# Cross-attention and mixture of experts: probabilities turned in 32x32 blocks on VectorE, context products on four 32-row tiles

## What was changed

TensorE's turns of the probabilities, with their two PSUM banks, go. VectorE turns the tiles in 32x32 blocks from SBUF to SBUF (`turn_probs`), one instruction of 512 columns for r = 0 and two for r = 1; the blocks land with 32 keys of a batch in each quarter of the partitions. The high part is copied by ScalarE and the low part subtracted by VectorE from there (three each a group, where there were four). The context products become 32 rows deep, four batches side by side on four row tiles: one block of keys for r = 0, two for r = 1, so 12 + 24 products of 512 columns a group in place of 24 of 64 rows. The unused half of the r = 0 tile is no longer kept. The context is loaded and split as 128x256 in place of 128x512. The order of work on all engines is rewritten as one frame a group, the row maxima, sums and inverses have buffers for each tile, the PSUM banks are dealt out anew, and the first part of the experts' stage has its own buffers for output and second layer norm.

```diff
-        turned = bank[0:2]
-        key_bank = [bank[2], bank[6], bank[2], bank[3], bank[4], bank[2], bank[6], bank[5]]
-        pv_bank = [bank[0:2], bank[3:5], bank[0:2], bank[3:5]]
-        last_turned = [bank[2], bank[5]]
-        last_pv_bank = [bank[4:6], [bank[0], bank[2]], [bank[1], bank[3]], bank[4:6]]
+        key_bank = [bank[4], bank[6], bank[0], bank[0], bank[1], bank[2], bank[4], bank[6]]
+        pv_bank = [bank[0:4], bank[1:5]]
+        last_score_bank = [bank[4], bank[6]]
+        last_pv_bank = [[bank[3], bank[0], bank[1], bank[2]], bank[3:7]]
...
+        hid_hi = sb("hid_hi", [P, 6, QT], F32R)
+        hid_lo = sb("hid_lo", [P, 6, QT], F32R)
+        pt_raw = sb("pt_raw", [P, 3, QT])
         probs = sb("probs", [P, 2, HEADS, SEQ])
-        craw = sb("craw", [P, 2, 4, P])
-        c_hi = sb("c_hi", [P, 2, 4, P], F32R)
-        c_lo = sb("c_lo", [P, 2, 4, P], F32R)
+        craw = sb("craw", [P, 2, 2, P])
+        c_hi = sb("c_hi", [P, 2, 2, P], F32R)
+        c_lo = sb("c_lo", [P, 2, 2, P], F32R)
...
+        pt_hi, pt_lo = hid_hi[:, 0:3], hid_lo[:, 0:3]
...
         def probs_part(r, half):
 
             if r == 0:
-                return probs[:, 0, :, 0:HALF], slice(0, HEADS)
+                return probs[:, 0].rearrange("p h k -> p (h k)")[:, 0:HEADS * HALF].rearrange(
+                    "p (h k) -> p h k", k=HALF), slice(0, HEADS)
             return probs[:, 1, 8 * half:8 * half + 8, :], slice(8 * half, 8 * half + 8)
+
+        def turned_part(t, r, half):
+
+
+            return t[:, 0:1, :] if r == 0 else t[:, 1:3, 256 * half:256 * half + 256]
+
+        def head_rows(t, r, b):
+            return t[:, :, r * P + b * HALF:r * P + (b + 1) * HALF]
...
-                nc.gpsimd.memset(probs[:, 0, :, HALF:SEQ], 0.0).then_inc(zero_made, 1)
-                pool.wait_ge(zero_made, 3)
...
+            def frame(i, parity, first, last=False):
+                group = 2 * i + parity
+                start_up = first and parity == 0
+                if not start_up:
+                    if not last:
                         split_ctx_t(group + 2, parity, i + 1)
-                    shift(group + r, 1 - r)
-                    normalise(group + r, 1 - r)
-                    if last:
-                        continue
-                    if r == 0 and not turn_early:
-                        split_ctx_t(group + 2, parity, i + 1)
-                    if s == 2:
-                        deviations(i + 1)
-                    if r == 1 and not first:
-                        deviation2(group - 2)
-                    if r == 1:
-                        split_ctx(group + 1, 1 - parity, i + parity)
+                    split_ctx(group + 1, 1 - parity, i + parity)
+                    normalise(group, 0)
+                shift(group, 1)
+                if start_up:
+                    split_ctx_t(group + 2, parity, i + 1)
+                normalise(group, 1)
+                if start_up:
+                    split_ctx(group + 1, 1 - parity, i + parity)
+                if parity == 1:
+                    deviations(i + 1)
+                if not first and not last:
+                    deviation2(group - 2)
+                shift(group + 1, 0)
...
-            def turn_probs(buf, v, into=turned):
-                for k in range(4):
-                    src = probs[:, buf, 8 * v + 2 * k:8 * v + 2 * k + 2, :].rearrange("p h k -> p (h k)")
-                    last = nc.tensor.transpose(into[v][:, k * P:(k + 1) * P], src, ident[:])
-                last.then_inc(pt_done, 1)
-
-            def probs_by_ctx(parity, b, into=pv_bank):
-
-                for part in range(3):
-                    w = c_lo if part == 1 else c_hi
-                    m = pt_lo if part == 2 else pt_hi
-                    for h2 in range(2):
-                        rows = slice(h2 * SEQ, (h2 + 1) * SEQ)
-                        last = nc.tensor.matmul(into[b][h2][:], w[rows, parity, b, :],
-                                                m[rows, :, parity, :, b * HALF:(b + 1) * HALF],
-                                                start=(part == 0), stop=(part == 2))
-                        if part == 2:
+            def probs_by_ctx(group, parity, r, into):
+
+                pe.wait_ge(pt_hi_made, nth(group, r, r))
+                pe.wait_ge(ctx_lo_made, group + 1)
+                steps = [(k, c, pt_hi) for k in range(1 + r) for c in (c_hi, c_lo)]
+                steps += [(k, c_hi, pt_lo) for k in range(1 + r)]
+                for n, (k, c, pt) in enumerate(steps):
+                    if n == 2 + 2 * r:
+                        pe.wait_ge(pt_lo_made, nth(group, r, r))
+                    for b in range(4):
+                        rows = slice(b * HALF, (b + 1) * HALF)
+                        last = nc.tensor.matmul(into[b][:], c[rows, parity, k, :], pt[rows, r + k, :],
+                                                start=(n == 0), stop=(n == len(steps) - 1))
+                        if n == len(steps) - 1:
                             last.then_inc(pv_done, 1)
...
+            def sum_heads(group):
+                pe.wait_ge(r_lo_made, 8 * group + 8)
+                at_least(pe, attn_copied, group)
+                at_least(pe, x2_made, group)
+                add_heads(range(HEADS))
+
+            def frame(i, parity, first, last=False):
+
 
 
                 group = 2 * i + parity
@@ -657,123 +667,72 @@
                 scores(group, parity, 1)
 
                 if start_up:
-                    pe.wait_ge(zero_made, 3)
-                    pe.wait_ge(mask_made, 3)
+                    pe.wait_ge(b_lo_made, 1)
                 else:
-                    pe.wait_ge(r_lo_made, 8 * group - 7)
-                pe.wait_ge(probs_made, nth(group, 0))
-                turn_probs(0, 0)
-                if not start_up:
-                    pe.wait_ge(r_lo_made, 8 * group - 6)
-                turn_probs(0, 1)
-                if not first:
-                    turn_attn(group - 2, acc[:, GT:2 * GT])
-
-                if not start_up:
-                    project_keys(1 - parity, 2, key_bank[2])
-                    pe.wait_ge(r_lo_made, 8 * group - 5)
+                    pe.wait_ge(keys_copied, 8 * group + 11)
                     project_keys(1 - parity, 3, key_bank[3])
-                pe.wait_ge(b_lo_made, 3) if start_up else pe.wait_ge(r_lo_made, 8 * group - 4)
+                    pe.wait_ge(r_lo_made, 8 * group - 3)
                 project_keys(1 - parity, 4, key_bank[4])
                 if not start_up:
-                    pe.wait_ge(keys_copied, 8 * group + 11)
+                    pe.wait_ge(r_lo_made, 8 * group - 2)
                 project_keys(1 - parity, 5, key_bank[5])
+                if start_up:
+                    pe.wait_ge(mask_made, 3)
+                    pe.wait_ge(b_lo_made, 3)
+                else:
+                    sum_heads(group - 1)
+                project_keys(1 - parity, 6, key_bank[6])
                 pe.wait_ge(masked, nth(group, 1, 1))
-                project_keys(1 - parity, 6, key_bank[6])
                 project_keys(1 - parity, 7, key_bank[7])
+                if last:
+                    turn_x2(0, bank[5], xn2_first)
                 if not start_up:
-                    pe.wait_ge(pt_lo_made, 4 * group + 2)
-                    probs_by_ctx(1 - parity, 2)
-                    pe.wait_ge(keys_copied, 8 * group + 13)
-                    pe.wait_ge(r_lo_made, 8 * group - 4)
-                    probs_by_ctx(1 - parity, 3)
-
-            def upper_slot(i, parity, first, last):
-
-
-                group = 2 * i + parity
-                start_up = first and parity == 0
+                    turn_attn(group - 1, acc[:, GT:2 * GT])
+
+                pe.wait_ge(keys_copied, 8 * group + 14)
+                probs_by_ctx(group, parity, 0, pv_bank[0])
 
                 pe.wait_ge(xt_landed[1 - parity], 16 * (i + parity + 1))
                 pe.wait_ge(keys_copied, 8 * group + 16)
+                if last:
+                    pe.wait_ge(x2_f_made, 1)
                 scores(group + 1, 1 - parity, 0)
-
-                if start_up:
-                    pe.wait_ge(pt_lo_made, 4 * group + 2)
-                else:
-                    pe.wait_ge(r_lo_made, 8 * group - 3)
-                pe.wait_ge(probs_made, nth(group, 1, 0))
-                turn_probs(1, 0)
-                if not start_up:
-                    pe.wait_ge(r_lo_made, 8 * group - 2)
-                pe.wait_ge(probs_made, nth(group, 1, 1))
-                turn_probs(1, 1)
-
-                if not last:
-                    pe.wait_ge(ct_lo_made, group + 3)
-                    project_keys(parity, 0, key_bank[0])
-                    project_keys(parity, 1, key_bank[1])
-                if not start_up:
-                    pe.wait_ge(r_lo_made, 8 * group)
-                    at_least(pe, attn_copied, group - 1)
-                    at_least(pe, x2_made, group - 1)
```

(205 more changed lines are left out.)

183 lines of the change are left out of this document (69 added, 114 removed).

## What the kernel has to compute

```python
q = (layernorm(x) @ Wq.T).reshape(b, s, 16, 64)
k = (ctx @ Wk.T).reshape(b, s, 16, 64)
v = (ctx @ Wv.T).reshape(b, s, 16, 64)
weights = einsum('bqhd,bkhd->bhqk', q, k) / 8 + key_mask + causal
out = einsum('bhqk,bkhd->bqhd', softmax(weights), v)
x = x + out.reshape(b, s, 1024) @ Wo.T + bo
x = x + moe(layernorm(x))   # top 2 of 16 experts, and the shared one
```

## Where the time went without the edit

| | before |
|---|---|
| time, median of 3 runs | 516.11 us (515.96 to 516.4) |
| profiled execution, its own time | 515.45 us |
| span of the profile | 513.7 us |
| TensorE matmul busy | 492.9 us (96%) |
| TensorE weight load busy | 398.0 us (77%) |
| VectorE busy | 385.6 us (75%) |
| ScalarE busy | 332.2 us (65%) |
| GpSimd busy | 323.1 us (63%) |

### Its profile

One profiled execution on the slowest core, in us unless ns is written; L12 is line 12 of the kernel. 1 busy time (PEld: TensorE's weight loads), 2 busy tenths in 40 slices (PEclk: granted clock), 3 DMA queues, 4 the chain that ended last, 5 costly groups with the idle time before them and its releaser, 6 DMA issues.

```text
span 513.7 us, 11305 instructions
## 1 busy us (share of the span) xinstructions
PE 492.9 (96%) x3457; PEld 398.0 (77%) x3457; DVE 385.6 (75%) x934; ACT 332.2 (65%) x616; POOL 323.1 (63%) x329
## 2 busy tenths in 40 slices
PE   7868999999999999999999999999899999999995
PEld 5656887788888878878878876887778778787884
DVE  4598697697697797787877966857797677776754
ACT  4557576585585585685775768755666667766553
POOL 3556546645646556555565458626978787788884
PEclk9999999999999999999999999999999999999999
DMA  8241001011011011010010030031415235143251
GB/s 261 50 152 42 23 21 42 2 41 41 0 41 41 0 41 41 0 41 31 10 41 13 18 131 1 1 108 59 141 47 169 86 104 169 62 140 108 92 176 41
DMA packets 21006, 33.74 MB, mean 66 GB/s; under 512 B 3892, under 2 KB 8052, under 8 KB 20852
## 3 DMA queue, kind: packets, MB, share of 16 engines
q1 hardware_dynamic: 20080, 31.84, 19.1%
q10 hardware_dynamic: 900, 1.58, 1.0%
HBM read 31.04 MB, written 2.36 MB: 65 GB/s over the span
## 4 chain that ended last, share of the span: by engine, by line
PE 61%; POOL 15%; issue 9%; DVE 7%; ACT 4%; DMA 2%; ACTq 1%; POOLq 0%; SPq 0%; DVEq 0%
PE bank L509 12%; PE bank L510 12%; PE bank L511 12%; POOL keys L472 10%; PE bank L576 9%; PE bank L558 8%; PE bank L566 5%; POOL pt_lo L477 2%; DVE keys L1373 1%; DMA keys<-in_wk 1%; DVE pt_lo L1088 1%; ACT probs L891 1%; DVE r_lo L1088 1%; DMA keys<-routes 1%; ACT keys L857 1%
## 5 line engine op out<-in xcount | busy, mean ns | idle before, releaser
L1088 DVE TENSOR_TENSOR r_lo<-bank,r_hi 128x512 fp32r<-128x512 f32 x128 | 79.5, 682 | 47.1 <-ACT r_hi L857 47.1
L472 POOL TENSOR_TENSOR keys<-keys 128x512 f32<-128x512 f32 x64 | 88.1, 1382 | 32.8 <-DVE keys L1373 26.7
L399 POOL TENSOR_TENSOR probs<-probs,row_max 128x512 f32<-128x512 f32 x48 | 50.2, 1046 | 62.8 <-DVE row_max L1169 62.8
L407 POOL TENSOR_TENSOR probs<-probs,inv 128x512 f32<-128x512 f32 x47 | 49.0, 1056 | 60.4 <-DVE inv L1179 60.4
L857 ACT ACTIVATE keys<-bank 128x512 f32<-128x512 f32 x128 | 72.8, 593 | 12.2 <-PE bank L511 7.3
L509 PE MATMUL bank<-ct_hi,m_hi 128*128 128x256 f32 x256 | 75.2, 294 | 0.8 <-POOL ct_lo L377 0.7
L509 PE MATMUL bank<-r_hi,b_hi 128*128 128x256 f32 x256 | 73.0, 285 | 1.3 <-DVE r_lo L1088 1.3
L510 PE MATMUL bank<-r_hi,b_lo 128*128 128x256 f32 x256 | 72.6, 284 | 0.0
L511 PE MATMUL bank<-r_lo,b_hi 128*128 128x256 f32 x256 | 72.5, 283 | 0.0
L510 PE MATMUL bank<-ct_hi,m_lo 128*128 128x256 f32 x256 | 72.4, 283 | 0.0
L511 PE MATMUL bank<-ct_lo,m_hi 128*128 128x256 f32 x256 | 72.3, 283 | 0.0
(11 more groups left out here) (154 smaller groups left out, 1207.7 us busy)
## 6 DMA issues: line engine op xcount, KB each, us to landing
keys<-routes SPq DMA_DIRECT2D x128, 128.0 KB, 2.8
craw<-in_ctx SPq DMA_DIRECT2D x32, 128.0 KB, 2.7
ctr<-in_ctx_t SPq DMA_DIRECT2D x16, 128.0 KB, 2.1
xt<-in_x_t SPq DMA_DIRECT2D x16, 128.0 KB, 2.3
out_x<-craw SPq DMA_DIRECT2D x8, 256.0 KB, 2.8
xall<-in_x SPq DMA_DIRECT2D x1, 1536.0 KB, 6.5
keys<-in_w_gate SPq DMA_DIRECT2D x1, 576.0 KB, 3.4
keys<-in_wq SPq DMA_DIRECT2D x2, 256.0 KB, 4.1
```

Source lines behind the costliest of these rows:

```text
L399: nc.gpsimd.tensor_tensor(part, part, row_max[:, heads].unsqueeze(2).to_broadcast(list(part.shape)), ALU.subtract).then_inc(shifted, 1)
L407: nc.gpsimd.tensor_tensor(part, part, inv[:, heads].unsqueeze(2).to_broadcast(list(part.shape)), ALU.mult).then_inc(probs_made, 1)
L472: nc.gpsimd.tensor_tensor(at, at, ring[:, n, :], ALU.mult).then_inc(scaled, 1)
L1088: sub = lambda dst, a, b: nc.vector.tensor_tensor(dst, a, b, ALU.subtract)
```

## Forecast, written ahead of the run

The prediction took TensorE to bound the kernel: 0.4 us saved a group, 6 to 7 us in all, takes 516.1 us to 509.5 us. Another 1.5 us for better overlap gave 508 us, range 488 to 517 us.

## Timing with the edit

Change in run time: +2.8%.

The changed kernel takes 531.12 us (median of 4 runs, 529.53 to 531.43) against 516.23 us (median of 4, 515.96 to 516.4): a ratio of 1.028 (1.026 to 1.030). The forecast was 508 us, faster.

What follows compares the result with a forecast made beforehand.

Steps and rivals of the forecast that it cites:

- That TensorE bounds the stage before: Steady group before the change: TensorE busy for all of 19.90 us, VectorE working 15.87 us; 16 such groups.
- What TensorE saves: Per group: transposes give up 1.8 us, context products go from 2.8 to 4.2 us; net 0.4 us, 6 to 7 us in all.
- The reading that transposes of 128 columns: Context products: each of 36 pays 0.117 us for loading 128 columns of weights, as the transposes' 0.12 us spacing suggested.
- The forecast's own branch with four products together: Context products: if four tiles stream together, 2.1 us for them; VectorE sets about 18 us a group, kernel near 488 us.
- the main line: Whole kernel: TensorE saves 0.4 us a group and VectorE can follow, giving 508 us; faster had chance 0.77.
- What VectorE gains: VectorE's group: three transposes more at 0.62 us each, one subtraction less; 1.2 us more, so 17.1 us a group.
- That 17.1 us of VectorE fit under TensorE's: Steady group: VectorE's 17.1 us fits below TensorE's 19.5 us, though the chain through softmax, transposes and split has little slack.
- the way to the other side: Serial dependency chain through VectorE: if waits and a dearer transpose make a group 20.4 us, kernel 524 us; slower 0.16.

## Review

### Why the prediction was wrong

**Main cause.** The change frees TensorE and puts the group on a closed ring of waits through VectorE's fixed order: second half of the context products, its high and low parts, softmax of the next upper tile, transposes, low parts, and four subtractions that must give back the banks for the next second half. The ring takes 20.4 us, where TensorE's own work took 19.8 us a group before. It is shown from two sides. Eight more matmuls, 1 us of TensorE, in each group cost nothing, in the place where it waited for VectorE (530.6 us, 1.0275 of the kernel before, against 1.0283 without them; period 20.4 us in both). And moving 1.1 us of VectorE's statistics out of the ring, to a place where it idled, with no work removed, brought the group to 19.5 us and the kernel to 518.4 us, 1.0026 of the kernel before. Over eleven groups that is 214.8 us, where the changed kernel took 225.1 and the kernel before 218.2: without that one piece in the ring the new form is the faster one in the steady groups, and what is left of the loss lies outside them.

**That TensorE bounds the stage before: right.** It was busy for all of 218.24 us over eleven groups.

**What TensorE saves: wrong, too small.** The forecast gave each 32-row product 0.117 us, as the price of loading its weights, so 4.2 us for 36, and, with 1.8 us for the turns that go, only 0.4 us of saving a group. The trace shows four starting together every 0.23 us. Over eleven groups TensorE works 19.2 us less, 1.7 us a group (1.8 us of turns, and products of 2.1 us in place of 2.8, would be 2.5 us; no run shows where the rest stays). The reading that transposes of 128 columns, at 0.12 us each, show a price that every product pays one by one held for products on the whole array, not for four on different row tiles. The Trainium skill, "TensorEngine Tiling (Array Packing)", section Key Properties, says that different tiles can load weights and multiply in parallel; the trace agrees, with four in 0.23 us. By this step alone the kernel would have been faster than forecast. The forecast's own branch with four products together, about 18 us a group and 488 us (by its 16 groups and 19.9 us a group it comes to 486), had TensorE's work about right, 18.1 us measured, and took the same wrong step as the main line: the group took 20.4 us all the same.

**What VectorE gains: nearly right.** 17.1 us a group forecast, 17.4 us measured over the eleven groups (15.75 before); a transpose of 512 columns takes 0.70 us where 0.62 was assumed.

**That 17.1 us of VectorE fit under TensorE's: the step that failed.** It took the longer of two sums of busy time as the period. VectorE's operations stand in one order with waits for ScalarE and GpSimd between them, and the order closes on itself through the shared banks. Such a ring lasts as long as its pieces on all engines in series, 20.4 us with VectorE idle for 3.1 us of it. The forecast had named this as the way to the other side, at just 20.4 us a group and 524 us, and had given slower only 0.16. That its 20.4 us is the measured period is luck: it stood there as a condition and was not added up from the pieces. Writing the new order of waits down, operation by operation from the rows, was the step left out.

**The end of the attention: not priced at all.** Of the 14.1 us between the spans, 6.9 us lie in the eleven steady groups, 4.9 us from the scores of group 13 to the experts' second set of logits, 1.8 us behind, 0.5 us ahead; no run looked into the last two. TensorE stands idle for 11.8 us in the second of these, against 1.3 us before the change; in the last group no keys are left to project, and it waits for VectorE four times, 8.7 us in all. Keeping TensorE busy with matmuls that nothing reads held the clock at 2.4 GHz there and shortened the stretch by 1.3 us, but not the kernel; holding back GpSimd's splits, or choosing the experts later, only moved the waits to the next operation (533.4 us with the first alone; 521.4 us for both together with the statistics moved, where this stretch took 1.4 us more than with the statistics moved alone). So the waits on VectorE are seen there, but that they are the whole loss of this stretch is not shown, and which order would take them away stays open.

**The transposes themselves are only a part.** Cut from 0.70 to 0.20 us each they gave 0.6 us a group, not 1.5 us (521.2 us, 1.0074): by the timeline, one hid a wait for the exponential and one ran into GpSimd's normalising.

### What to carry to other kernels

When an engine at 100% is relieved, the next period can be set by a ring of waits that is longer than the largest sum of busy time (here 20.4 us against 18.1): follow the new order of each engine through its semaphores and buffers until it comes back to its start, and add the pieces. Inside such a ring, work that nobody there waits for belongs where its engine idles; here moving 1.1 us of it gave 0.9 us a group, while cutting 1.5 us of transposes, mostly beside the ring, gave 0.6 us. The last round of a software pipeline has its own price: here TensorE idled 11.8 us in the last groups, where it had idled 1.3 us.

### What the runs showed of the hardware

A VectorE operation with both inputs in SBUF did not get through while GpSimd ran a large operation with inputs in SBUF, however small its own size: two operations of 64 columns, 0.23 us alone, took 2.09 and 2.27 us and ended 0.09 and 0.08 us behind GpSimd's splits of 2.61 and 2.34 us. A subtraction of 512 columns took 1.76 us under GpSimd and 0.68 us without it, while transposes, with one input, kept their 0.65 us a piece beside GpSimd's split of 2.86 us. Beside GpSimd's power on two columns (0.94 us, from 117.67) two such subtractions kept their 1.29 us. Before the change this subtraction read one input from PSUM and took 0.60 us a piece with GpSimd's splits at work:

```profile
329.38 2.42 DVE L1088 TENSOR_TENSOR pt_lo<-bank,pt_hi 128x512 fp32r<-128x512 f32 x4
```

The Trainium skill, "SBUF — State Buffer", section "SBUF: two separate sides", calls the pair of ports that the two engines share an exclusive lock, held for a whole instruction, which a VectorE operation with two SBUF inputs needs against a GpSimd operation that reads SBUF; the traces agree for GpSimd's splits and normalising, while the subtractions beside its power of two columns show no delay.

The granted clock fell to 1.2 GHz behind waits of 2.6 and 3.5 us in the last group and stayed at 2.4 GHz there when the waits were filled with matmuls; the matmuls of 256 columns of the sum over heads, 28 of them, came every 0.21 us instead of every 0.12 us while it was low.
